# Graph network on one core: the message pass takes its turned match from a product of target digits, and keeps its node sums channel by node

## What was changed

In the message pass:

- `eq` is built once (32 columns) instead of in four copies (128), by comparing with a shifted row of `iota`.
- The turned match no longer comes from seven transposes and a copy by ScalarE. Two rows that hold the high and the low seven bits of each edge's target are stored beside the edge attributes; TensorE multiplies them by `pick` in `edge_product`, ahead of the product with `We_b`, and VectorE compares the result in `match` (waiting for `dst_ready`), between `b_low` and the count `inside`.
- The node sums are formed with `rr` as the weights and `eq` as the moving operand, 97 channels by 32 nodes, and added to `acc_m`, now channel by node, with one addition.
- VectorE waits for `landed` in `add_source` only; TensorE waits for a new count `edged` of landed edge groups.
- GpSimd no longer waits after the first gather of a group until the group before has landed; it waits, ahead of a group, for the node sums of a step two or more back (`s_ready`, `LEAD_M = 2`).

Around it: the node network's statistics are taken in the stage of the edge statistics, its affine form is applied by a product (`node_fix`) at the start of the message pass, and the stage behind the message pass is rewritten with the affine form as a product (`sum_fix`) and the layer norm pipelined by blocks of four tiles. In the setup VectorE forms the digits. The order of the four parts of a step on VectorE, and of what is left of it on TensorE, stays. The attention layers keep their code; their pacing has a new name.

```diff
-LEAD = 1
+LEAD_M = 2
 
 WA = 32
...
+TBW = WA + 5
 
 PARTS = [(0, 0), (1, 0), (2, 0), (0, 1), (1, 1), (0, 2)]
 KE = len(PARTS) * DE
+KD = KE + 2
+DIGIT = 7
 
 
...
-        within = sb("within", [P, P, 2])
         base_w = sb("base_w", [P, NWA + 1])
...
+                dve.tensor_scalar(select[:, :, WA + 4], select[:, :, WA + 4], small[:, 1:2], None, ALU.add)
+                dve.tensor_scalar(pick[:], ones[0:KD, 0:D], small[0:KD, 2:3], None, ALU.mult).then_inc(s_const, 1)
...
-                dve.wait_ge(s_const, 6)
...
+                for k, (of_digit, by, op) in enumerate(zip(digits, (DIGIT, (1 << DIGIT) - 1), (ALU.arith_shift_right, ALU.bitwise_and))):
+                    if k:
...
+                    dve.tensor_copy(of_digit, dst_d).then_inc(s_digit, 1)
                 dve.wait_ge(s_load, LOADED)
                 dve.tensor_copy(dstf[:, TPG:], work[:, 0:NG * TPG].bitcast(I32)).then_inc(s_const, 1)
-                dve.wait_ge(s_const, 8)
+                dve.wait_ge(s_const, 6)
                 split(dve, s_split, e_all, e_part)
 
                 we, spare = wt["We6"][:], work[0:KE, 2048:2048 + D]
-                n = 8
+                n = 6
...
@@ -610,6 +629,23 @@
 
             @block.vector
             def _(dve):
+                for b in range(NB):
+                    m = min(512, N - b * 512)
+                    last = dve.bn_stats(lnst[0:D, b, :], nfT[:, b * 512:b * 512 + m])
+                last.then_inc(s_nodes, 1)
+                dve.wait_ge(s_nodes, 1)
+                dve.bn_aggr(small[0:D, 42:44], lnst[0:D, 0:NB, :].rearrange("p n s -> p (n s)")).then_inc(s_nodes, 1)
+                dve.wait_ge(s_nodes, 2)
+                dve.tensor_scalar(small[0:D, 43:44], small[0:D, 43:44], EPS, None, ALU.add).then_inc(s_nodes, 1)
+                dve.wait_ge(s_nodes, 4)
+                dve.reciprocal(small[0:D, 43:44], small[0:D, 43:44]).then_inc(s_nodes, 1)
+                dve.wait_ge(s_nodes, 5)
+                dve.tensor_tensor(small[0:D, 43:44], small[0:D, 43:44], cols[:, 1:2], ALU.mult).then_inc(s_nodes, 1)
+                dve.wait_ge(s_nodes, 6)
+                dve.tensor_tensor(small[0:D, 42:43], small[0:D, 42:43], small[0:D, 43:44], ALU.mult).then_inc(s_nodes, 1)
+                dve.tensor_scalar(lift_n[:, 0:D], ident[0:D, 0:D], small[0:D, 43:44], None, ALU.mult).then_inc(s_nodes, 1)
+                dve.wait_ge(s_nodes, 7)
+                dve.tensor_tensor(lift_n[:, D:D + 1], cols[:, 2:3], small[0:D, 42:43], ALU.subtract).then_inc(s_nodes, 1)
                 with dve.Fori(0, FULL // 4) as i:
                     for j in range(4):
                         dve.wait_ge(s_ru, 4 * i + j + 1)
...
@@ -659,11 +696,14 @@
                     def load_edges(g, k):
                         sp.dma_start(edge_ring[:, k * GE:(k + 1) * GE], edge_parts[:, bass.ds(g * GE, GE)]).then_inc(s_edge[k], 16)
 
+                    def tell_edges(k, turn):
+
+                        sp.wait_ge(s_edge[k], turn * 16 + 16)
+                        sp.sem_inc(edged, TPG)
+
                     def hand_over(k, turn):
 
                         sp.wait_ge(s_gat[k], before[len(range(k, NG, RING))] + turn * (16 * TPG) + 16 * TPG)
-                        if with_edges:
-                            sp.wait_ge(s_edge[k], turn * 16 + 16)
                         sp.sem_inc(landed, TPG)
...
@@ -683,18 +723,25 @@
                     if with_edges:
                         for g in range(ERING):
                             load_edges(g, g)
+                        tell_edges(0, 0)
                     for g in range(LAG):
+                        if with_edges:
+                            tell_edges(g + 1, 0)
...
@@ -703,28 +750,19 @@
 
                 @block.gpsimd
                 def _(pool):
-                    gone = {n: passes * (16 * TPG * n) if isinstance(passes, int) else pool.snap(passes * (16 * TPG * n))
-                            for n in {len(range(k, NG, RING)) for k in range(RING)}}
-
-                    def settle(k, turn, n):
-                        pool.wait_ge(s_gat[k], gone[len(range(k, NG, RING))] + turn * (16 * TPG) + 16 * n)
-                        pool.sem_inc(settled, 1)
-
                     def gather(g, k, c):
                         if k % CHUNK == 0:
                             pool.wait_ge(s_idx[k // CHUNK], c * 16 + 16)
                         if not (isinstance(g, int) and g < RING):
                             pool.wait_ge(freed, g - (RING - 1))
-                        if not with_edges and not (isinstance(g, int) and g <= LEAD):
-                            pool.wait_ge(a_sems["t_ready"], g - LEAD)
-                            pool.sem_inc(settled, 1)
+                        if not (isinstance(g, int) and g <= emit.lead):
+                            pool.wait_ge(emit.steps_told, g - emit.lead)
+                            pool.sem_inc(paced, 1)
                         pool.sem_inc(begun, 1)
                         for j in range(TPG):
                             at = k % CHUNK * TPG + j
                             pool.indirect_dma_start(rows[:, k % RING, j, 0:width], None, table,
                                                     bass.IndirectOffsetOnAxis(ap=idx[:, k // CHUNK, at:at + 1], axis=0)).then_inc(s_gat[k % RING], 16)
-                            if with_edges and j == 0 and not (isinstance(g, int) and g == 0):
-                                settle((k - 1) % RING, 2 * c + (k - 1) // RING, TPG)
                     for g in range(2 * CHUNK):
                         gather(g, g, 0)
...
@@ -766,6 +804,7 @@
 
                 @block.vector
                 def _(dve):
+                    emit.vector_first(dve)
                     take_pairs(dve, emit.vector_quads, emit.vector(dve))
 
                 @block.scalar
@@ -775,18 +814,19 @@
 
                 @block.tensor
                 def _(pe):
+                    emit.tensor_first(pe)
...
-        eqT = work[0:3 * WA, 1792:1792 + GE].bitcast(BF16).rearrange("p (s j n) -> p s j n", s=2, j=TPG)
+        edge_ring = big[0:KD, EDGES_AT:EDGES_AT + ERING * GE // 2].bitcast(BF16)
+        eq = work[:, 0:2 * TPG * WA].rearrange("p (s j n) -> p s j n", s=2, j=TPG)
+        eqT = work[0:3 * WA, 1792:1792 + GE].bitcast(BF16).rearrange("p (s e) -> p s e", s=2)
         uT = work[0:D + 1, 2688:2688 + 2 * GE].rearrange("p (s e) -> p s e", s=2)
         vsum = work[:, 4480:4480 + TPG * D].rearrange("p (j c) -> p j c", j=TPG)
         rr = work[:, 5152:5152 + 2 * TPG * MW].rearrange("p (s j c) -> p s j c", s=2, j=TPG)
...
             sems = shared
             vector_quads, scalar_quads, tensor_quads = (0, 1, 2, 3), (), (4,)
+            steps_told, lead = step_sems["s_ready"], LEAD_M
+
+            @staticmethod
+            def tensor_first(pe):
+                for b, ts in enumerate(tiles):
+                    if b >= 2:
+                        pe.wait_ge(s_node_added, b - 1)
+                    for t in ts:
+                        last = pe.matmul(ps[:, 6 + b % 2, (t - ts[0]) * D:(t - ts[0] + 1) * D], XT[:, t * P:(t + 1) * P], node_fix[:],
+                                         start=True, stop=True)
+                    last.then_inc(s_node, 1)
+
+            @staticmethod
+            def vector_first(dve):
+                for b, ts in enumerate(tiles):
+                    dve.wait_ge(s_node, b + 1)
+                    a = xn[:, ts[0]:ts[-1] + 1, :]
+                    dve.tensor_tensor(a, a, ps[:, 6 + b % 2, 0:len(ts) * D].rearrange("p (t c) -> p t c", c=D),
+                                      ALU.add).then_inc(s_node_added, 1)
 
             @staticmethod
             def vector(dve):
@@ -815,11 +876,8 @@
                     dve.wait_ge(s["s_ready"], k + 1)
                     if not (isinstance(k, int) and k == 0):
                         dve.wait_ge(shared["done"], k)
-                    low = big[:, bass.ds(at("tile", 2), MW)]
-                    high = big[:, bass.ds(at("tile", 2) + MW, MW)]
-                    dve.scalar_tensor_tensor(low, ps[:, 6 + par, 0:MW], withins[:, bass.ds(at("within", 2), 1)], low, ALU.mult, ALU.add)
-                    dve.scalar_tensor_tensor(high, ps[:, 6 + par, 0:MW], withins[:, bass.ds(at("within", 2) + 1, 1)], high,
-                                             ALU.mult, ALU.add).then_inc(shared["done"], 1)
+                    sums = big[0:MW, bass.ds(at("node", 2), WA)]
+                    dve.tensor_tensor(sums, sums, ps[0:MW, 6 + par, 0:WA], ALU.add).then_inc(shared["done"], 1)
 
                 def add_squares(k, par, at):
                     dve.wait_ge(s["squares_ready"], k + 1)
@@ -829,21 +887,23 @@
 
                 def match(q, par, at):
 
-                    wait_positive(dve, shared["landed"], at("ready", 0), dve_wanted)
                     d = dstf[:, bass.ds(at("ready", 0), TPG)]
-                    for h in range(H):
-                        last = dve.scalar_tensor_tensor(
```

(173 more changed lines are left out.)

158 lines of the change are left out of this document (77 added, 81 removed).

## What the kernel has to compute

```python
def _mlp(h, W, b, gamma, beta):
    h = jax.nn.relu(h @ W + b)
    mu = jnp.mean(h, axis=0)
    var = jnp.mean(jnp.square(h - mu), axis=0)
    return gamma * (h - mu) * jax.lax.rsqrt(var + EPS) + beta

node_feat = _mlp(x, W_node, b_node, g_node, beta_node)
edge_feat = _mlp(edge_attr, W_edge, b_edge, g_edge, beta_edge)
message = jnp.concatenate([x[row], x[col], edge_feat], axis=1)
message = _mlp(message, W_msg, b_msg, g_msg, beta_msg)
agg = jax.ops.segment_sum(message, col, num_segments=node_feat.shape[0])
return agg + node_feat
...
x = _layernorm(x + gnn(x), axis=-1)
x = _layernorm(x + three_attention_layers(x), axis=-1)
```

## Baseline

| | |
|---|---|
| median of three runs | 9527.0 us (9526.21 to 9532.76) |
| the profiled execution | 9528.21 us, its span 9526.4 us, mean granted TensorE clock 0.631 |
| PE, DVE, ACT, POOL busy over the span | 70%, 49%, 39%, 66% |
| PE, DVE, ACT, POOL busy in 1500 to 2500 us, in the message pass | 957.7, 521.4, 257.8, 695.5 us of 1000 |
| mean granted TensorE clock in 1500 to 2500 us | 0.55 |
| PE, DVE, POOL busy in 2900 to 4800 us, in the attention layers | 1165.6, 863.7, 1390.1 us of 1900 |

### One profiled run, no edit

How to read it: one execution, slowest core, us unless ns; L and a number is a source line. 1 busy time by engine, 2 the same in 40 slices (tenths; PEclk the granted TensorE clock), 3 DMA queues, 4 the chain that set the end, 5 groups by cost and what they waited for, 6 DMA issues and landing times. The chain is left out here.

```text
span 9526.4 us, 140803 instructions
## 1 busy us (share of the span) xinstructions
PE 6709.8 (70%) x32264; PEld 5926.1 (62%) x32264; DVE 4649.8 (49%) x12446; ACT 3700.0 (39%) x7463; POOL 6268.7 (66%) x6482
## 2 busy tenths in 40 slices
PE   3989999999994666666666666666667666666666
PEld 2278888888884555555556555555556555555555
DVE  4945555555554444444443444444443444444445
ACT  1922222222222444444442444444442444444442
POOL 0066666666654777777773777777773777777772
PEclk8555555555555666666665666666665666666665
DMA  7111111111111222222221222222221222222221
GB/s 126 37 39 39 39 39 39 39 39 39 39 30 30 42 42 42 42 42 42 42 42 26 42 42 42 42 42 42 42 42 26 42 42 42 42 42 42 42 42 25
DMA packets 338291, 393.33 MB, mean 41 GB/s; under 512 B 225462, under 2 KB 232542, under 8 KB 336054
## 3 DMA queue, kind: packets, MB, share of 16 engines
q0 software_dynamic: 206976, 330.75, 17.2%
q1 hardware_dynamic: 131270, 62.12, 3.5%
HBM read 366.44 MB, written 25.99 MB: 41 GB/s over the span
## 5 line engine op out<-in xcount | busy, mean ns | idle before, releaser
L724 POOL DMA_INDIRECT rows<-table_a,idx x4851 | 4606.0, 949 | 1578.8 <-issue 1399.4
L1279 PE MATMUL ps<-rows,work 128*128 x9744 | 1778.7, 353 | 893.8 <-ACT work L1211 883.3
L724 POOL DMA_INDIRECT rows<-table_m,idx x1617 | 1610.6, 996 | 1190.3 <-DMA idx<-in_src_dram 485.5
L1279 PEld LDWEIGHTS ps<-rows,work 128*128 128x128 f32 x9744 | 1646.3, 262 | 1091.8 <-issue 1090.1
L1262 PE MATMUL ps<-ident,work 128*128 128x128 f32 x4872 | 1162.5, 412 | 1386.2 <-ACT work L1218 1382.4
L1262 PEld LDWEIGHTS ps<-ident,work 128*128 128x128 f32 x4872 | 907.6, 215 | 1475.6 <-issue 1346.0
L1218 ACT ACTIVATE work<-work,small 128x896 f32<-128x896 f32 x696 | 725.0, 1042 | 2452.8 <-DVE big L1136 2414.7
L1144 DVE CUSTOM_DVE_ANT_0 work<-work,ps 128x896 f32<-128x896 f32 x696 | 756.6, 1087 | 1196.9 <-issue 906.4
L1155 DVE SCALAR_TENSOR_TENSOR work<-dstf,big,select 128x224 f32 x696 | 314.0, 451 | 1909.3 <-SPq L667 1908.9
L1270 PE MATMUL ps<-ident,work 128*128 128x128 f32 x4872 | 1105.1, 399 | 91.3 <-DVE work L1165 91.3
L1270 PEld LDWEIGHTS ps<-ident,work 128*128 128x128 f32 x4872 | 993.0, 219 | 96.0 <-DVE work L1165 96.0
(11 more groups left out here) (245 smaller groups left out, 7139.2 us busy)
## 6 DMA issues: line engine op xcount, KB each, us to landing
rows<-table_a,idx POOLq DMA_INDIRECT x4851, 2.5
rows<-table_m,idx POOLq DMA_INDIRECT x1617, 2.5
edge_parts<-big SPq DMA_DIRECT2D x6, 1617.0 KB, 7.7
big<-edge_parts SPq DMA_DIRECT2D x231, 42.0 KB
work<-edge_parts SPq DMA_DIRECT2D x50, 192.0 KB
table_a<-work SPq DMA_DIRECT2D x3, 2474.5 KB, 20.5
b_dram<-big SPq DMA_DIRECT2D x3, 1176.0 KB, 8.0
big<-b_dram SPq DMA_DIRECT2D x3, 1176.0 KB, 22.3
```

Of the source, the lines that this page charges most:

```text
L724: pool.indirect_dma_start(rows[:, k % RING, j, 0:width], None, table, bass.IndirectOffsetOnAxis(ap=idx[:, k // CHUNK, at:at + 1], axis=0)) ...
L1279: last = pe.matmul(ps[:, 6 + par, 0:D + 1], probT[:, par, j, :], rows_of(at("slot", 3))[:, j, 0:D + 1], start=(j == 0), stop=(j == TPG - 1))
```

## On the chip

New time over old: 1.0496, so slower.

| | before | after |
|---|---|---|
| median | 9526.4 us (8 runs) | 9998.1 us (8 runs, 9995.04 to 10006.4) |
| ratio | | 1.0496, 95% interval 1.0484 to 1.0507 |
| span of the profiled execution | 9526.4 us | 10005.9 us |
| granted TensorE clock, whole span | 0.631 | 0.611 |
| PE, DVE, POOL busy | 70%, 49%, 66% | 64%, 46%, 64% |

A forecast was written before the change was run, and what follows sets the result against it. The prediction took a closed VectorE-TensorE loop to bound the message pass at 11.9 us a step: 9527 + 490 for 231 groups - 20 at the edges = 9997 us, given as 9990, range 9780 to 10140.

The forecast's parts named there:

- The closed loop: Message pass: VectorE waits for the same step's digit product, issued behind the message product, then releases node sums; 12.3 us a step.
- VectorE's remaining chain: Message pass, VectorE: from the count to the end of source line L867 in each step, 3.11 us.
- The node sums saved: Message pass, TensorE: node sums and message product, 7.33 us, lose about 0.5 us for 32 instead of 97 columns.
- The comparison from PSUM at 1.07 ns per element: Message pass, VectorE: comparing 896 digit-product elements takes about 1.1 us a step.
- The clock's give-back: Message pass, TensorE: a fuller clock part of the time, as 0.55 before, lowers the step from 12.3 to 11.9 us.
- the sum: Whole kernel: 9527 us plus 490 for 231 groups at 2.1 us more each, less 20, gives 9997 us.
- The edges: Outside the message pass: the stage behind saves about 35 us, digits and the node product add some 15.
- The way to the other side: Message pass: loop open or TensorE at full clock, GpSimd sets the step; 9276 us; chance of faster 0.10.
- GpSimd's floor: Message pass: GpSimd's issues without the landing wait, about 8.75 us a step.

## Review

### Why the prediction was right

The prediction gave 9990 us, between 9780 and 10140, because a new wait would close a loop between VectorE and TensorE. The change took the kernel from 9526.4 to 9998.1 us, and the loop is what the traces show.

The main cause of the slowdown is the place of one wait. VectorE waits for the digit product of a step ahead of its addition of the gathered rows, and TensorE issues that product only behind the message product; so the two engines work one behind the other, and once in every step VectorE stood still for up to 4.50 us and TensorE for up to 3.88 us. A step of the message pass grew from 10.06 us on average to 12.26 us. With the comparison that takes that product moved behind the row addition, and nothing else changed, the kernel took 9352.5 us, 0.9795 of the kernel before on the same chip (0.9779 to 0.9811), instead of 1.0496. The lower clock is not the main cause: from 1500 to 2500 us the granted TensorE clock fell from 0.55 to 0.50, but it was 0.50 as well in that faster kernel.

Point by point:

- **The closed loop, forecast as 12.3 us.** It measured 12.26 us. Node sums and message product: forecast 6.83, measured 6.65. Digit product and all hand-overs: forecast 1.28, measured 1.39. Comparison: forecast 1.1, measured 1.13 to the next start. VectorE's remaining chain: forecast 3.11, measured 3.09, for it was read from the same instructions before. Opening the loop in part, by moving the comparison behind count, window and squares only, took off the 1.3 us that these last: the step was 10.95 us.
- **The node sums saved 0.77 us, not 0.5.** They went from 3.26 to 2.49 us. The fourteen weight loads of one step went from 3.06 to 2.36 us, by a factor of 0.77, where the weights shrank from 128 to 97 columns, 0.76. The moving operand fell from 97 to 32 columns, a factor of 0.33, so the time followed the loads; how much of it the moving operand accounts for was not tried by itself. The Trainium skill, "TensorE: Matmul & The Clock Gate", section "Step-by-step: what each phase is for", states that a weight load's time scales with the column count; by that rule, the trace agrees. One step's weight loads and products of the node sums, before and then after:

```profile
1805.19 3.06 PEld L957 LDWEIGHTS ps<-work 128*128 128x128 f32 x14 [0.18 <-issue]
1805.23 3.26 PE L957 MATMUL ps<-work 128*128 128x97 f32 x14
```

```profile
1817.12 2.36 PEld L1002 LDWEIGHTS ps<-work 128*97 128x97 f32 x14 [4.62 <-issue]
1817.13 2.49 PE L1002 MATMUL ps<-work 128*97 128x32 f32 x14 [3.88 <-DVE work L928]
```

- **The comparison from PSUM at 1.07 ns per element** was read from two shapes of another instruction, 384 elements in 543 ns and 288 in 440. The new one takes 1206 ns for 896 elements, with 1.13 us between its start and the next. Its output is bf16 and it has no second tensor, and it is no faster for that. The Trainium skill, "VectorE: DVE Perf Modes", section "Why PSUM operands drop a tier", states that an operand in PSUM limits how far VectorE can speed up, and an fp32 one to the plain rate. The trace agrees: 1206 ns is no less than 896 elements at 1.07 ns.
- **The clock's give-back of 0.4 us a step did not come.** The prediction took the clock of 0.55 granted before as a guide and lowered the step from 12.3 to 11.9 us. From 1500 to 2500 us of the changed kernel the granted clock was 0.50, which is the lower level, 1.2 GHz, throughout, with TensorE 69% busy. This step of the prediction missed.
- **It was hidden by a second miss.** The step before was read as 9.76 us from two neighbouring groups. Over the whole pass it was 2335.1 us / 232 = 10.06 us, since about every tenth group GpSimd waited 2.8 us instead of 1.0, and that step and the next took some 11.6 and 10.5 us (the first gathers of three groups in a row, in the kernel before):

```profile
1538.98 1.16 POOL L724 DMA_INDIRECT rows<-table_m,idx  x1 [1.02 <-DMA rows<-table_m,idx]
...
1550.57 1.50 POOL L724 DMA_INDIRECT rows<-table_m,idx  x1 [2.78 <-issue]
...
1561.06 1.07 POOL L724 DMA_INDIRECT rows<-table_m,idx  x1 [1.03 <-DMA rows<-table_m,idx]
```

  The added time per step was therefore 2.20 us, not the 2.5 us of 12.26 less 9.76, and near the 2.1 us that the sum used. The pass grew by 510 us, forecast 490.
- **The edges.** Forecast 35 saved behind the pass and 15 lost in front; measured 44.3 and 6.5, and 7.6 us more in the attention layers and what follows. Together 30 us saved, forecast 20.
- **The way to the other side.** With the loop open the kernel was forecast at GpSimd's floor of 8.75 us a group and 9276 us. With the comparison moved behind the row addition it took 9352.5 us, with 9.31 us a group: GpSimd's gathers took 1026 ns on average there and not the 0.94 us of the forecast, with 0.30 us between them. In the kernel before they had already taken 997 ns on average in the same stretch, so the reading of seven issues of 0.94 us was too short. The direction stood, and the floor was too low.
- **GpSimd's new wait** of 2.67 us a group looked like a cause, and isn't one. With GpSimd allowed to run four steps ahead of the node sums instead of two, the kernel took 10015.8 us (1.0487 of before, 1.047 to 1.0505), and the wait was 2.68 us.

The time forecast, 9997 us in the sum (given as 9990), and the one measured, 9998.1 us, are closer than the terms deserve. Two misses of the message pass nearly cancel: without a clock that came back a step was 0.36 us longer than forecast, and the step before was 0.30 us longer than read. That closeness is luck; the loop, its length of 12.26 us and the direction are not.

### What to carry to other kernels

Count a step by the chain that it closes and not by the busy time that it sheds: a new wait in an engine that works in order holds back all that stands behind it, and here the transposes, three of four comparison copies and part of the node sums were saved and one wait in the wrong place cost more. Ask of each new wait where its producer stands in its own engine's order, and put the wait behind whatever the next step of that producer needs; both cures came from that question: moving the consumer, the comparison, behind the row addition on VectorE (9352.5 us) and moving the producer, the digit product, ahead of the message product on TensorE (9531.2 us in one run), where the kernel before took 9551.8 us. Take the step from the whole stage (its length by its count), not from two neighbouring periods.

### What the runs showed of the hardware that was not expected

The granted clock did not follow TensorE's busy share in the profile. In the message pass (1500 to 2500 us) it was 0.55 with TensorE 96% busy in the kernel before, 0.50 with 90% in the kernel with the comparison moved behind the row addition, and 0.50 with 69% in the changed kernel; in the attention layers of the changed kernel it was 0.67 with 62%:

```profile
3500.00:5300.00 1800.00, 1119.46 (x5731) 1035.52 (x5731) 831.93 (x2463) 823.20 (x1845) 1362.79 (x1435) 0.67 0.21 42
```

The Trainium skill, "TensorE: Matmul & The Clock Gate", section "What's actually happening", ties the clock to how busy TensorE has been recently; the busy time of the profile alone does not give it here, and what in these instruction streams decides it was not tried.

GpSimd's issues of one and the same gather lasted 0.94 us mostly, but in each step of the changed kernel some took longer, as here, where VectorE's comparison (L901), count (L906), window (L908) and addition of squares (L886), and later its rectifier (L928), run at the same time:

```profile
1812.77 1.21 DVE L901 TENSOR_SCALAR work<-ps,base_w,select 96x896 bf16<-96x896 f32 x1 [4.50 <-PE ps L977]
1813.22 1.57 POOL L764 DMA_INDIRECT rows<-table_m,idx  x1 [0.31 <-issue]
...
1814.42 0.85 DVE L886 TENSOR_TENSOR work<-work 128x672 f32<-128x672 f32 x1
...
1816.13 0.86 DVE L928 SCALAR_TENSOR_TENSOR work<-work,small 128x672 f32<-128x672 f32 x1
1816.39 1.42 POOL L764 DMA_INDIRECT rows<-table_m,idx  x1 [0.30 <-issue]
```

The comparison alone does not do it. In the kernel in which the row addition stands right behind the comparison, the 91 issues that began during the comparison between 1200 and 2200 us all lasted 0.94 to 0.96 us:

```profile
1807.06 1.21 DVE L910 TENSOR_SCALAR work<-ps,base_w,select 96x896 bf16<-96x896 f32 x1 [3.21 <-PE ps L982]
1807.51 0.94 POOL L764 DMA_INDIRECT rows<-table_m,idx  x1 [0.30 <-issue]
...
1808.19 0.91 DVE L922 TENSOR_TENSOR work<-ps,rows 128x384 f32<-128x384 f32 x2
```

Nearly all issues of over 1.05 us in the changed kernel, 154 of 156 between 1200 and 2200 us, overlap the addition of squares or the rectifier, both with 672 fp32 elements from and to SBUF. But in the kernel before it was 110 of 199, and many that overlap stay short. From 1500 to 2500 us the mean issue went from 997 ns before to 1093 after, and to 1026 with the comparison moved behind the row addition, where GpSimd sets the step and this counts. No run removed either instruction, so this is an overlap seen in the traces and not a cause shown.
